# LayerNorm statistics: one VectorE step per operation instead of one block per LayerNorm

## The diff under test

Each operation of the statistics becomes a step `("ln", ...)` of its own, except that the `bn_aggr` of all tiles stay together. Before self-attention, the statistics ("a") are a stream merged over the first half of the attention steps of a head group, at 350 ns a step, instead of one step before them. Before cross-attention ("c") they share out the `START_COST` that stood behind the block. Before the feed-forward part ("b") `bn_stats` and `bn_aggr` stay where they were, and the 12 small operations are handed out two (in the last stretch four) ahead of each following piece. The last batch element's cross-attention statistics ("x") are split too, but at cost 0, so nothing is put between them. Scratch memory of "a" is separate from that of "b" and "c". In the last stretch the last dense stream begins at 1.04 instead of 0.98 of the attention's length and ends at 1.76 instead of 1.7.

```diff
+LN_CHAIN = 12
...
+def statistics_steps(s, l, b, first, end, cost):
+
+    for i in range(end - first + 1 + LN_CHAIN):
+        yield ("ln", s, l, b, first, end, i), cost
...
-            yield ("x_stats", 1, n // NG % BATCH, half * TPB, (half + 1) * TPB), 0
+            yield from statistics_steps("x", 1, n // NG % BATCH, half * TPB, (half + 1) * TPB, 0)
...
     if b + 1 < BATCH:
-        yield ("stats_a", *((0, b + 2) if b + 2 < BATCH else (1, 0))), 0
         yield from values_steps(0, b + 1)
         yield ("load", n + NG + 1), 0
         yield from merged((exponentials_steps(n + NG), EXPS, 0.0, 1.0), (maxima_steps(n + NG + 1), MAXIMA, 0.25, 0.85),
-                          (out_projection_steps(b), OUT, 0.10, 0.60))
+                          (out_projection_steps(b), OUT, 0.10, 0.60),
+                          (statistics_steps("a", *((0, b + 2) if b + 2 < BATCH else (1, 0)), 0, NT, 350), 21 * 350, 0.0,0.5))
...
-    yield ("stats_a", 0, 1), 0
-    yield from merged((exponentials_steps(0), EXPS, 0.0, 1.0), (maxima_steps(1), MAXIMA, 0.0, 0.85))
+    yield from merged((exponentials_steps(0), EXPS, 0.0, 1.0), (maxima_steps(1), MAXIMA, 0.0, 0.85),
+                      (statistics_steps("a", 0, 1, 0, NT, 350), 21 * 350, 0.0,0.5))
...
         if g == 0 and b < BATCH - 1:
-            yield ("stats_a", 1, b + 1), 0
+            beside.append((statistics_steps("a", 1, b + 1, 0, NT, 350), 21 * 350, 0.0,0.5))
         if g == 1 and b < BATCH - 1:
             beside.append((front_steps(1, b + 1), FRONT1, 0.0, 1.0))
         yield from merged(*beside)
...
-    group = 2 if last else 4
+    group, waiting = 2 if last else 4, []
 
     def pieces(t, stage):
+        if waiting and stage < 18:
+            for _ in range(4 if last else 2):
+                if waiting:
+                    yield (waiting.pop(0)), 60
         if stage < 10:
             yield from cross(t, stage)
         elif stage == 10:
             if t % group == group - 1:
-                yield ("f_begin" if l else "b_begin", b, t + 1 - group, t + 1), 300
+                parts = [step for step, _ in statistics_steps("b", l, b, t + 1 - group, t + 1, 0)]
+                waiting.extend(parts[group + 1:])
+                for step in parts[:group + 1]:
+                    yield step, 60
             if t == NT - 1 and not last:
                 yield ("f_load_down" if l else "b_load_down", b), 0
         elif stage == 20:
@@ -436,7 +450,8 @@
     if (l, b) in ((0, 0), (0, 1), (0, 2)):
         yield ("x_load", l, b), 0
     if not last:
-        yield ("x_begin", l, b), START_COST
+        yield ("x_begin", l, b), 0
+        yield from statistics_steps("c", l, b, 0, NT, START_COST / 21)
...
     order += [step for step, _ in merged((second_layer_steps(BATCH - 1), NG * POWERS, 0.0, 1.0),
                                          (dense_steps(1, BATCH - 2), cross1 + ffn1, 0.0, 1.05),
-                                         (dense_steps(1, BATCH - 1), cross1 + ffn1, 0.98, 1.7))]
+                                         (dense_steps(1, BATCH - 1), cross1 + ffn1, 1.04, 1.76))]
...
-        ln_stats, ln_t, ln_v = sb("ln_stats", [P, NT, 6]), sb("ln_t", [P, NT]), sb("ln_v", [P, NT])
-        stats_mem = {s: (ln_stats, sb(f"ln_mv_{s}", [P, NT, 2]), sb(f"ln_y_{s}", [P, NT]), ln_t, ln_v) for s in "abc"}
+        scratch_a, scratch_bc = [(sb(f"ln_stats_{s}", [P, NT, 6]), sb(f"ln_t_{s}", [P, NT]), sb(f"ln_v_{s}", [P, NT]))
+                                 for s in ("a", "bc")]
+        stats_mem = {}
+        for s, (stats, tmp, v) in (("a", scratch_a), ("b", scratch_bc), ("c", scratch_bc)):
+            stats_mem[s] = stats, sb(f"ln_mv_{s}", [P, NT, 2]), sb(f"ln_y_{s}", [P, NT]), tmp, v
+        stats_mem["x"] = stats_mem["a"]
...
-        def x_ready(engine, l, b):
-
-            if l == 0:
+        def x_ready(engine, s, l, b, end):
+
+            if s == "b":
+                engine.wait_ge(*empty("x_out", l, b, end - 1, 0))
+            elif s == "c" and l == 0:
+                engine.wait_ge(*empty("proj", b, end - 2))
+            elif s in ("c", "x"):
+                engine.wait_ge(x_powered, 2 * (b + 1) * NG - (2 - end // TPB))
+            elif l == 0:
                 engine.wait_ge(x_here[b], 16)
             else:
                 engine.wait_ge(*empty("b_down", b, NT - 1))
...
-            def layer_norm_stats(b, s, first=0, end=NT):
+            def ln(s, l, b, first, end, i):
+
+
                 stats, mv, y, tmp, v = stats_mem[s]
                 y, tmp, v = y[:, first:end], tmp[:, first:end], v[:, first:end]
-                for t in range(first, end):
-                    st = e.bn_stats(stats[:, t, :], X[:, b, t, :])
-                note(st)
-                after()
-                for t in range(first, end):
-                    ag = e.bn_aggr(mv[:, t, :], stats[:, t, :])
-                note(ag)
-                after()
-                note(e.tensor_scalar(v[:, :], mv[:, first:end, 1:2].rearrange("p t o -> p (t o)"), EPS_LN, None, ALU.add))
                 yi, vi = y[:, :].bitcast(I32), v[:, :].bitcast(I32)
-                after()
-                note(e.tensor_scalar(yi, vi, 1, None, ALU.logical_shift_right))
-                after()
-                note(e.tensor_scalar(yi, yi, -1.0, RSQRT_BITS, ALU.mult, ALU.add))
-                for _ in range(3):
-                    after()
-                    note(e.tensor_tensor(tmp[:, :], y[:, :], y[:, :], ALU.mult))
-                    after()
-                    note(e.scalar_tensor_tensor(tmp[:, :], tmp[:, :], -0.5, v[:, :], ALU.mult, ALU.mult))
-                    after()
-                    note(e.scalar_tensor_tensor(y[:, :], tmp[:, :], 1.5, y[:, :], ALU.add, ALU.mult))
-                for t in range(first, end):
-                    stats_end[s, t] = own[0]
+                tiles, k = end - first, i - (end - first)
+                if i == 0:
+                    x_ready(go, s, l, b, end)
+                if i < tiles:
+                    op = e.bn_stats(stats[:, first + i, :], X[:, b, first + i, :])
+                else:
+                    go.wait_ge(dve_own, ln_done[s])
+                    if k == 0:
+                        for t in range(first, end):
+                            op = e.bn_aggr(mv[:, t, :], stats[:, t, :])
+                    elif k == 1:
+                        op = e.tensor_scalar(v[:, :], mv[:, first:end, 1:2].rearrange("p t o -> p (t o)"), EPS_LN, None,
+                                             ALU.add)
+                    elif k == 2:
+                        op = e.tensor_scalar(yi, vi, 1, None, ALU.logical_shift_right)
+                    elif k == 3:
+                        op = e.tensor_scalar(yi, yi, -1.0, RSQRT_BITS, ALU.mult, ALU.add)
+                    elif k % 3 == 1:
+                        op = e.tensor_tensor(tmp[:, :], y[:, :], y[:, :], ALU.mult)
+                    elif k % 3 == 2:
+                        op = e.scalar_tensor_tensor(tmp[:, :], tmp[:, :], -0.5, v[:, :], ALU.mult, ALU.mult)
+                    else:
+                        op = e.scalar_tensor_tensor(y[:, :], tmp[:, :], 1.5, y[:, :], ALU.add, ALU.mult)
+                note(op)
+                ln_done[s] = own[0]
+                if k == LN_CHAIN:
+                    for t in range(first, end):
+                        stats_end[s, t] = own[0]
 
             def normed(dst, b, s, t):
                 _, mv, y, _, _ = stats_mem[s]
                 go.wait_ge(dve_own, stats_end[s, t])
                 return e.tensor_scalar(dst, X[:, b, t, :], mv[:, t, 0:1], y[:, t:t + 1], ALU.subtract, ALU.mult)
-
-            def stats_a(l, b):
-                x_ready(go, l, b)
-                layer_norm_stats(b, "a")
 
...
```

More of the change, by code:

```diff
@@ L471, in schedule @@
             phases.append((second_layer_steps(b), round1, dense_steps(1, b - 1), cross1 + ffn1))
-    order = [("stats_a", 0, 0)] + [step for step, _ in merged((front_steps(0, 0), FRONT0, 0.0, 1.0), (fold_steps(0, 0, 3), 3 * FOLD, 0.0, 1.0))]
+    order = [step for step, _ in statistics_steps("a", 0, 0, 0, NT, 0)] + [step for step, _ in merged((front_steps(0, 0), FRONT0, 0.0, 1.0), (fold_steps(0, 0, 3), 3 * FOLD, 0.0, 1.0))]
     order += [("load", 0), ("load", 1)] + [step for step, _ in fold_steps(0, 3, 3)]
@@ L477, in schedule @@
                                          (dense_steps(1, BATCH - 2), cross1 + ffn1, 0.0, 1.05),
-                                         (dense_steps(1, BATCH - 1), cross1 + ffn1, 0.98, 1.7))]
+                                         (dense_steps(1, BATCH - 1), cross1 + ffn1, 1.04, 1.76))]
     for t in (0, TPB):
-        assert order.index(("x_stats", 1, BATCH - 1, t, t + TPB)) < order.index(("x_norm", 1, BATCH - 1, t))
+        assert order.index(("ln", "x", 1, BATCH - 1, t, t + TPB, TPB + LN_CHAIN)) < order.index(("x_norm", 1, BATCH - 1, t))
     return [s for s in order if s[0] != "pause"]
@@ L1309, in vector_program @@
             go = Waits(e)
```

(18 more changed lines are left out.)

## The computation

```python
def _layernorm(x, axis=-1, eps=1e-05):
    m = jnp.mean(x, axis=axis, keepdims=True)
    v = jnp.var(x, axis=axis, keepdims=True)
    return (x - m) / jnp.sqrt(v + eps)

x = x + _L0_attn_ref(_layernorm(x, axis=-1), L0_attn_w_attn, L0_attn_w_proj)
x = x + _L0_xattn_ref(_layernorm(x, axis=-1), ctx_768, L0_xattn_Wq, L0_xattn_Wk, L0_xattn_Wv, L0_xattn_Wo, L0_xattn_bo)
x = x + _L0_ffn_ref(_layernorm(x, axis=-1), L0_ffn_w_gate, L0_ffn_w_up, L0_ffn_w_down)
x = x + _L1_attn_ref(_layernorm(x, axis=-1), L1_attn_W)
x = x + _L1_xattn_ref(_layernorm(x, axis=-1), ctx_768, L1_xattn_Wq, L1_xattn_Wk, L1_xattn_Wv, L1_xattn_Wo, L1_xattn_bo)
x = x + _L1_ffn_ref(_layernorm(x, axis=-1), L1_ffn_w_gate, L1_ffn_w_up, L1_ffn_w_down)
```

## Baseline

| | before |
|---|---|
| time, median of 3 (us) | 2796.06 (2794.24 to 2796.11) |
| profiled execution: its time / its span (us) | 2795.88 / 2794.6 |
| TensorE matmul (PE) busy | 2300.2 us, 82% |
| VectorE (DVE) busy | 1944.9 us, 70% |
| ScalarE (ACT) busy | 1405.2 us, 50% |
| GpSimd (POOL) busy | 668.2 us, 24% |
| share of the chain of waits on PE / DVE / ACT | 13% / 12% / 7% |
| `bn_stats`, line 1331, 192 of them | 65.9 us busy, 410 ns each, 1% of the chain |

### One profiled run, no edit

How to read it: one execution, slowest core, us unless ns; L and a number is a source line. 1 busy time by engine, 2 the same in 40 slices (tenths; PEclk the granted TensorE clock), 3 DMA queues, 4 the chain that set the end, 5 groups by cost and what they waited for, 6 DMA issues and landing times. The chain is left out here.

```text
span 2794.6 us, 41968 instructions
## 1 busy us (share of the span) xinstructions
PE 2300.2 (82%) x15458; PEld 1357.9 (49%) x15518; DVE 1944.9 (70%) x4990; ACT 1405.2 (50%) x2817; POOL 668.2 (24%) x844
## 2 busy tenths in 40 slices
PE   7797789968899776788778967887988889879877
PEld 4343345535455333445345544554555455646555
DVE  2744767687477887576955669667766776678677
ACT  4355343434534433343546556754766476757531
POOL 0010002000022002220013322344543444435322
PEclk9898799989999888898899989998999989999999
DMA  6545221202502103311041121211221212311000
GB/s 182 117 109 127 53 69 36 56 24 56 136 23 62 34 15 74 92 30 41 9 87 25 46 49 25 66 36 47 57 53 31 51 27 55 55 30 34 9 1 15
DMA packets 102671, 149.62 MB, mean 54 GB/s; under 512 B 11962, under 2 KB 90146, under 8 KB 95842
## 3 DMA queue, kind: packets, MB, share of 16 engines
q1 hardware_dynamic: 102466, 146.94, 22.6%
HBM read 97.88 MB, written 49.02 MB: 53 GB/s over the span
## 5 line engine op out<-in xcount | busy, mean ns | idle before, releaser
L1916 ACT ACTIVATE prob<-bank 128x512 f32<-128x512 f32 x576 | 323.8, 602 | 337.3 <-PE bank L996 188.9
L1954 ACT ACTIVATE prob<-prob 128x512 f32<-128x512 f32 x576 | 342.5, 633 | 141.2 <-DVE prob L1499 140.3
L1445 DVE CUSTOM_DVE_ANT_0 bank<-bank,mask_qk 128x128 f32<-128x128 f32 (+3 forms) x512 | 244.1, 505 | 94.6 <-PE bank L979 93.4
L979 PE MATMUL bank<-SK,SQ 102*128 102x512 bf16 (+3 forms) x768 | 217.6, 356 | 82.2 <-DVE row_max L1445 19.7
L2186 POOL TENSOR_TENSOR prob<-prob,Y 128x256 f32<-128x256 f32 (+1 forms) x320 | 210.2, 668 | 313.2 <-ACT prob L1954 308.7
L1187 PE MATMUL bank<-arena 128*128 128x385 f32 (+2 forms) x576 | 223.6, 513 | 24.4 <-DMA arena<-A_dram 17.4
L996 PE MATMUL bank<-SQ,SK 105*128 105x512 bf16 (+3 forms) x768 | 225.7, 342 | 21.8 <-DVE row_max L1449 7.0
L1216 PE MATMUL bank<-arena 128*128 128x256 f32 (+2 forms) x880 | 238.4, 396 | 4.7 <-ACT arena L2058 4.7
L1499 DVE TENSOR_SCALAR prob<-bank 128x512 int32<-128x512 int32 x288 | 192.6, 681 | 49.0 <-PE bank L1066 47.6
L1066 PE MATMUL bank<-SQ,SK 96*128 96x512 bf16 (+3 forms) x768 | 189.5, 338 | 34.7 <-DVE prob L1499 18.0
L1272 PE MATMUL bank<-arena 128*128 128x352 f32 x512 | 188.1, 499 | 17.7 <-ACT arena L1851 14.8
(11 more groups left out here) (224 smaller groups left out, 4505.7 us busy)
## 6 DMA issues: line engine op xcount, KB each, us to landing
qk_dram<-qk_parts SPq DMA_DIRECT2D x128, 192.0 KB, 2.8
SQ<-qk_dram SPq DMA_DIRECT2D x32, 384.0 KB
SK<-qk_dram SPq DMA_DIRECT2D x32, 384.0 KB
SQ<-qk_dram SPq DMA_DIRECT2D x32, 256.0 KB
SK<-qk_dram SPq DMA_DIRECT2D x32, 256.0 KB
A_dram<-arena SPq DMA_DIRECT2D x48, 154.0 KB
VO_dram<-arena SPq DMA_DIRECT2D x48, 154.0 KB
arena<-A_dram SPq DMA_DIRECT2D x4, 1232.0 KB, 12.4
```

The costliest lines, as they stand in the source:

```text
L979: e.matmul(bank[:, 0:width], SQ[s][0:MAX_ROW, h, t * P:(t + 1) * P], SK[s][0:MAX_ROW, h, k0:k0 + width], start=True, stop=True).then_inc(r ...
L1445: masked = e.tensor_tensor_reduce(bank[:, 0:width], bank[:, 0:width], mask_qk[:, HALF - width:HALF], 1.0, NEG, ALU.add, ALU.max, to)
L1916: e.activation(prob[number % NPROB][:, :], bank[:, :], ACT.Exp).then_inc(scalar_emptied, 1)
L1954: e.activation(pr, pr, ACT.Square, bias=EPS_POW / 2, scale=0.5).then_inc(squared, 1)
```

## A guess before measuring

No single bound: TensorE is busiest and stops where VectorE empties banks late. From 2796 us, 14 us gained at the blocks and 1 us lost to the later begin gave 2783 us, range 2764 to 2799 us.

## On the chip

Change in run time: +0.83%.

The changed kernel takes 2819.03 us (median of four, 2811.43 to 2824.79) against 2796.09 us. The ratio is 1.0083, 95% interval 1.0068 to 1.0098: slower by 23 us, where 13 us faster was forecast.

The account below looks back on a forecast made before the run.

Parts of the forecast that it names:

- It only puts other steps between them: At the statistics blocks: no VectorE work removed, every operation and the order of dependence stay, and banks are emptied meanwhile.
- The way to the other side: Statistics ready later and a longer attention stream: dense steps drift, last dense stream ends some 8 us later; 2804 us.
- The gain: TensorE's idle time around the statistics blocks: a quarter to a third of 50 us recovered, 12 to 16 us.
- the pair that the prediction read: Two statistics blocks together from 1769.97 us: VectorE held 11.7 us, TensorE waits 3.94 us for the power step at 1781.64.
- some 4 us at each: At each of three places where two statistics blocks stand together: some 4 us of TensorE's idle time recovered.
- little at the other blocks: At statistics blocks outside the three pairs: little of TensorE's idle time recovered.
- The later begin of the last dense stream: In the last stretch, whose end is bound by VectorE: shifting moves little, 0 to 3 us lost.

## Review

### Why the prediction was wrong

**The main cause.** The change gives the new statistics steps costs that the merge of the streams counts, and so it moves other steps, some 3,900 of the 5,534 that it does not touch. With all statistics spread but the other steps kept in their old order, the kernel took 2760.29 us; with nothing added to that but the 350 ns that each statistics step before self-attention counts in the outer merges it took 2822.00 us, the time of the changed kernel (2819.03). That cost alone, on the kernel before with its blocks left whole, made it 43 us slower (2841.84 against 2798.72).

**"It only puts other steps between them" failed.** The prediction took the order of all other steps as given and summed only what happens at the blocks. But 7,350 ns were added to the attention stream and not to its declared total, which put its end at 1.068 of the declared length instead of 1.007. Dense steps (cross-attention and feed-forward) moved up to 39 places earlier in the list and attention steps up to 22 later, and in two passes of the second layer the dense stream ended 10 us before attention where it had ended 2 us after it. This could be summed up from the diff without a chip.

**The way to the other side was named, but mis-sized.** The prediction named a drift of dense steps against attention as the strongest way to be slower, and gave it 2804 us, as 8 us at the end, with a chance of 0.14 for any loss. The drift cost 62 us, not 8, and not at the end: 42 us of it in two passes of the second layer, where TensorE was idle for 51.5 us in each instead of 36.3 and ran its matmuls at a granted clock of 0.93 instead of 0.95. Behind these two passes, where the 8 us were expected, it cost nothing.

**The gain was mis-sized too.** The prediction counted 12 to 16 us for broken-up blocks, 4 us for each of three pairs and little for the rest. In the old order it was 37 us (2760.29 against 2796.89, ratio 0.9875, 0.9859 to 0.9892), 27 us by the seven LayerNorms before self-attention and 10 us by the others. At the pair that the prediction read, the mechanism was right: TensorE's wait of 3.94 us for the power step went. The two other pairs had waits of 8.45 and 2.86 us of the same kind, 15.3 us in all three, so "some 4 us at each" was near in sum. The term that failed is "little at the other blocks": 20 of the 37 us came in layer 1, which has no such pair (it ended at 1387.8 instead of 1408.2 us). Which waits went there was not followed up.

**What the order did to the gain at the pair.** In the changed kernel the 3.94 us wait turned into one of 4.76 us for the first normalised tile of cross-attention, and the 8.45 us wait at the first pair into one of 8.37 us. With all spread in the old order those waits were 0.54 and 2.40 us.

**The later begin of the last dense stream was about right.** It was forecast at 0 to 3 us; alone on the kernel before it gave 3 us, not clear of noise (ratio 1.0009, 0.9997 to 1.0022), and 4.4 us on the kernel with everything spread in the old order.

**TensorE's clock.** Where TensorE waits more, its granted clock is lower in the same rows: in one pass 2152 matmuls took 265.97 us at 0.93, and 2149 took 259.68 us at 0.95, so of the 21.5 us that the counted cost adds to that pass some 6 are slower matmuls and 15 are waiting. The Trainium skill, "TensorE: Matmul & The Clock Gate", section "What's actually happening", says that the array is throttled by default and activity lets it go up, between 1.2 and 2.4 GHz; the trace agrees in direction, since both means lie between these two levels and the pass with 15 us more idle time has the lower one. What the 6 us would be at an equal clock, no run shows.

**Queues in order.** In the changed kernel GpSimd stood idle for 12.03 us, until 1952.52 us, before a scaling step of the dense stream whose input was not ready. Behind that step stood a product of the powers; ScalarE had ended the squares for it at 1946.1 us, and TensorE waited 8.35 us for it. The Trainium skill, "Trainium Architecture — The Big Picture", section "Inside one NeuronCore", says that each engine has an instruction stream of its own and that they meet only at semaphores; the trace agrees, since GpSimd's step waited for VectorE, and TensorE in its turn for GpSimd.

**What stays open.** One chain of waits was followed in full. Of the 62 us, 42 lie in two passes of the second layer, 12 in the pass before them and 9 in layer 1 (one trace each); which displaced neighbours cost how much was not resolved. The 60 ns that each statistics step before the feed-forward counts move dense steps the other way, and put alone into the kernel with all spread in the old order they cost 31.9 us, so here a move in either direction cost time; how far the old order is from the best one, no run shows.

### What to carry to other kernels

Where one list of steps is made by merging streams by cost, a step's cost is a change of the order of everything else. When steps are split or added, give the new ones together no more cost in the outer merges than what they replace had, compare the order of all the untouched steps with the old one first, and only then tune the costs as a change of its own. Raising the declared total with the cost is another way, which no run here tried. To tell the two apart on the chip, run the cost without the work and the work without the cost.

### What the runs showed that was not expected

Moving untouched steps by up to 10 of some 5,500 places, with no work added, cost 31.9 us (1.2%), and by up to 39 places 61.7 us (2.2%). A third move, by up to 13 places but only in the last stretch, cost 4.4 us. The largest of them was in the idle time of TensorE and in its matmuls at once: over the whole span the busy time of PE was 2301.8 us (mean granted clock 0.924) with all spread in the old order and 2324.4 us (0.916) with the cost put in, for the same 15518 matmuls.
